# Scale and shift folded into the decoder's norms, and two biases moved, in a two-layer model on one core

### What is the reference?

```python
sa = attention(y, y, y, causal=True)
y = layernorm(y + sa, g1, beta1)       # (x - mu) * rsqrt(var + EPS) * gamma + beta
ca = attention(y, Z, Z, causal=False)
y = layernorm(y + ca, g2, beta2)
h = relu(y @ w1 + b1)
y = layernorm(y + h @ w2 + b2, g3, beta3)
```

```python
v = x @ Wv.T + bv
out = softmax(scores) @ v              # per head
return out @ Wo.T + bo
```

### What does the change do?

Three edits. The decoder's three norms are done by `normal_affine`: four tile instructions (subtract the mean, times the gain) are issued ahead of the wait for n_inv, and four behind the Newton step (times the inverse deviation, plus the shift). The third norm writes into X directly, with X as its shift; the row be3 is added to X ahead, in `decoder_sum`. The row bv is no longer added to Y: during the self attention TensorE transposes it, ScalarE copies it, TensorE multiplies it by WoT, and VectorE adds the product to the row bo. The addition of bo to X moves out of `result` to `add_bias`, for half 0 to the end of round 6 and for half 1 to round 9 behind the statistics of half 0.

```diff
 # TensorE, masked self attention
             for h in range(2):
+                if h == 0:
+                    pe.transpose(bank[4][:, 0:P], rcol("bv"), ident).then_inc(h_bvt, 1)
+                else:
+                    pe.wait_ge(h_bvc, 1)
+                    pe.matmul(bank[4][:, P:2 * P], slot(9)[:, 0:P], mcol("WoT"), start=True, stop=True).then_inc(h_bvo, 1)
                 idle((3, 8)[h], 5)
 # ScalarE
                 if h == 0:
                     copy_turned(spT(0))
+                    act.wait_ge(h_bvt, 1)
+                    act.activation(slot(9)[:, 0:P], bank[4][:, 0:P], ACT.Copy).then_inc(h_bvc, 1)
 # VectorE
+            def normal_affine(h, buf, n, g, dst, shift):
+                ts = range(h * HT, (h + 1) * HT)
+                hs = slice(h * HT, (h + 1) * HT)
+                dve.wait_ge(n_var, n)
+                v, r, w = ve[:, hs], ry[:, hs], rt[:, hs]
+                dve.tensor_scalar(v, mv[:, hs, 1], EPS, None, ALU.add)
+                for t in ts:
+                    last = dve.scalar_tensor_tensor(buf[:, t, :], buf[:, t, :], mv[:, t, 0:1], rcol(g), ALU.subtract, ALU.mult)
+                step(last)
+                dve.wait_ge(n_inv, n)
+                step(dve.tensor_tensor(w, r, r, ALU.mult))
+                step(dve.scalar_tensor_tensor(w, w, -0.5, v, ALU.mult, ALU.mult))
+                step(dve.scalar_tensor_tensor(r, w, 1.5, r, ALU.add, ALU.mult))
+                for t in ts:
+                    last = dve.scalar_tensor_tensor(dst[:, t, :], buf[:, t, :], ry[:, t:t + 1], shift(t), ALU.mult, ALU.add)
+                return last
-            def affine(h, buf, g, b):
...
             def norm1(h, n):
-                normal((h,), Y2, Y2, n, lambda h: affine(h, Y2, "g1", "be1").then_inc(tok_ready, 1))
+                normal_affine(h, Y2, n, "g1", Y2, lambda t: rcol("be1")).then_inc(tok_ready, 1)
...
             norm1(0, attended(0))
             var[1] = attended(1)
+            dve.wait_ge(h_bvo, 1)
+            dve.tensor_tensor(rcol("bo"), bank[4][:, P:2 * P], rcol("bo"), ALU.add).then_inc(h_bvx, 1)
...
                 step(dve.tensor_tensor(v, v, along("b2"), ALU.add))
+                xv = X[:, h * HT:(h + 1) * HT, :]
+                dve.tensor_tensor(xv, xv, along("be3"), ALU.add)
                 dve.wait_ge(f_out, h + 1)
...
             def decoder_end(h, n):
-                normal((h,), Y2, Y2, n, lambda h: step(affine(h, Y2, "g3", "be3")))
-                step(dve.tensor_tensor(half(X, h), half(Y2, h), half(X, h), ALU.add))
+                step(normal_affine(h, Y2, n, "g3", X, lambda t: X[:, t, :]))
                 return statistics((h,), X)
...
                 if g == 3:
                     dve.wait_ge(h_o, u + 1)
-                    v = Y[:, h * HT:(h + 1) * HT, :]
-                    dve.tensor_tensor(v, v, along("bv"), ALU.add).then_inc(tok_ready, 1)
-                    xv = X[:, h * HT:(h + 1) * HT, :]
-                    step(dve.tensor_tensor(xv, xv, along("bo"), ALU.add))
+                    dve.sem_inc(tok_ready, 1)
+
+            def add_bias(h):
+                xv = X[:, h * HT:(h + 1) * HT, :]
+                step(dve.tensor_tensor(xv, xv, along("bo"), ALU.add))
...
                 if u == 9:
                     var[0] = statistics((0,), X)
+                    add_bias(1)
...
                 if u >= 2:
                     result(u - 2)
+                if u == 6:
+                    add_bias(0)
```

More of the change, by code:

```diff
@@ L246, in build @@
         f_h, f_relu, f_out, f_sum = (sem("f_" + n) for n in ("h", "relu", "out", "sum"))
+        h_bvt, h_bvc, h_bvo, h_bvx = (sem("h_" + n) for n in ("bvt", "bvc", "bvo", "bvx"))
         h_w, h_zero, h_mask, strips_loaded, qk_loaded = (sem(n) for n in ("h_w", "h_zero", "h_mask", "strips_loaded", "qk_loaded"))
@@ L1356, in normal @@
                         after(h)
+            def normal_affine(h, buf, n, g, dst, shift):
[14 more added lines that the diff above has]
+                return last
             def along(name):
                 return rcol(name).rearrange("p (a h) -> p a h", a=1).to_broadcast([P, HT, D])
-            def affine(h, buf, g, b):
-                v = buf[:, h * HT:(h + 1) * HT, :]
-                step(dve.tensor_tensor(v, v, along(g), ALU.mult))
-                return dve.tensor_tensor(v, v, along(b), ALU.add)
             def cross(call, between=None):
@@ L1626, in norm1 @@
             def norm1(h, n):
-                normal((h,), Y2, Y2, n, lambda h: affine(h, Y2, "g1", "be1").then_inc(tok_ready, 1))
+                normal_affine(h, Y2, n, "g1", Y2, lambda t: rcol("be1")).then_inc(tok_ready, 1)
             def norm2(h, n):
-                normal((h,), Y2, Y2, n, lambda h: affine(h, Y2, "g2", "be2").then_inc(tok_ready, 1))
+                normal_affine(h, Y2, n, "g2", Y2, lambda t: rcol("be2")).then_inc(tok_ready, 1)
             norm1(0, attended(0))
             var[1] = attended(1)
+            dve.wait_ge(h_bvo, 1)
+            dve.tensor_tensor(rcol("bo"), bank[4][:, P:2 * P], rcol("bo"), ALU.add).then_inc(h_bvx, 1)
             def other_norms(t):
```

### Where does the old version spend its time?

The page is one execution under the profiler, slowest core; times in us unless marked ns, Lnnn a source line. Parts: engine busy times, 40 slices in busy tenths (PEclk is TensorE's granted clock), DMA queues, the critical chain, the costliest instruction groups (busy, mean ns, idle before and its releaser), DMA issues.

```text
span 527.6 us, 9075 instructions
## 1 busy us (share of the span) xinstructions
PE 458.9 (87%) x2968; PEld 331.0 (63%) x2968; DVE 414.4 (79%) x1002; ACT 310.4 (59%) x582; POOL 117.6 (22%) x116
## 2 busy tenths in 40 slices
PE   4684888999999999786888878999777999999996
PEld 3341456777777787452435667788765557777774
DVE  4389967677777776678886987999988788888885
ACT  4255136566776675441233589898652367777774
POOL 2011002012221220064000253335400022222320
PEclk9988799999999999997799989999888999999999
DMA  8971000111101100000010000000001011111101
GB/s 268 395 226 49 15 2 6 55 60 60 47 14 60 60 1 1 0 2 0 2 40 1 1 2 2 1 1 2 1 2 41 1 41 40 40 40 40 40 2 40
DMA packets 9014, 22.43 MB, mean 43 GB/s; under 512 B 2272, under 2 KB 4496, under 8 KB 8976
## 3 DMA queue, kind: packets, MB, share of 16 engines
q1 hardware_dynamic: 8976, 21.95, 12.4%
HBM read 21.42 MB, written 0.52 MB: 42 GB/s over the span
## 4 chain that ended last, share of the span: by engine, by line
PE 57%; DVE 25%; ACT 7%; issue 5%; DMA 3%; SPq 2%; DVEq 0%; ACTq 0%
PE pair L372 13%; PE pair L374 12%; PE pair L373 12%; DMA arena<-in_zT 3%; PE pair L753 2%; PE pair L774 2%; DVE st L1327 2%; PE pair L779 2%; DVE arena L1695 2%; PE turn L553 1%; DVE Y L1350 1%; PE turn L366 1%; PE turn L372 1%; PE pair L452 1%; DVE Y2b L1350 1%
## 5 line engine op out<-in xcount | busy, mean ns | idle before, releaser
L372 PE MATMUL pair<-yTh,wh 128*128 128x512 f32 x134 | 62.0, 463 | 3.3 <-ACT work L984 3.2
L1210 POOL TENSOR_TENSOR wl<-wraw,wh 128x512 fp32r<-128x512 f32 x24 | 31.1, 1297 | 110.5 <-ACT wh L917 110.5
L1153 ACT ACTIVATE work<-pair,vec 128x512 f32<-128x512 f32 x64 | 44.0, 688 | 19.9 <-PE pair L374 17.5
L1794 DVE TENSOR_TENSOR pair<-work,turn 128x512 f32<-128x512 f32 x64 | 44.4, 696 | 13.4 <-ACT work L1153 12.1
L373 PE MATMUL pair<-yTl,wh 128*128 128x512 f32 x134 | 52.9, 395 | 0.0
L374 PE MATMUL pair<-yTh,wl 128*128 128x512 f32 x134 | 52.8, 394 | 0.0
L1571 DVE TENSOR_TENSOR pair<-work,pair 128x512 f32<-128x512 f32 x48 | 33.3, 695 | 24.3 <-PE pair L374 20.6
L452 PE MATMUL pair<-g3b,zerob 128*128 128x512 bf16 x172 | 45.7, 406 | 7.5 <-POOL selb L1188 6.8
L984 ACT ACTIVATE work<-pair 128x512 f32<-128x512 f32 x64 | 38.3, 598 | 14.5 <-PE pair L374 13.9
L1008 ACT ACTIVATE ph<-pair 128x512 fp32r<-128x512 f32 x48 | 28.7, 599 | 22.9 <-DVE pair L1571 22.9
L372 PE MATMUL pair<-ph,wh 128*128 128x512 f32 x96 | 38.6, 402 | 2.7 <-DVE pl L1591 2.6
(11 more groups left out here) (289 smaller groups left out, 1175.6 us busy)
## 6 DMA issues: line engine op xcount, KB each, us to landing
wraw<-in_w SPq DMA_DIRECT2D x8, 768.0 KB, 4.3
arena<-in_zT SPq DMA_DIRECT2D x8, 514.0 KB, 10.9
wraw<-in_w SPq DMA_DIRECT2D x7, 512.0 KB, 3.2
arena<-in_z SPq DMA_DIRECT2D x6, 512.0 KB, 13.1
mat<-in_mat SPq DMA_DIRECT2D x1, 768.0 KB, 15.1
mat<-in_mat SPq DMA_DIRECT2D x48, 2.0 KB
row<-in_row SPq DMA_DIRECT2D x1, 576.0 KB, 15.3
mat<-in_mat SPq DMA_DIRECT2D x1, 520.0 KB, 15.4
```

Of the source, the lines that this page charges most:

```text
L372: pe.matmul(out, ah, bh, start=start, stop=False)
L1153: act.activation(act_out[q % 2], UP1[q % 4], ACT.Relu, bias=vec[:, bass.ds(at, 1)])\
L1210: pool.tensor_tensor(wl[k][:, cols], wraw[:, cols], wh[k][:, cols].bitcast(F32), ALU.subtract)\
L1794: dve.tensor_tensor(UP1[q % 4], act_out[q % 2], bank[h], ALU.mult).then_inc(m["mul"], 1)
```

### How long did it take before?

| what | value |
|---|---|
| median of three runs | 532.34 us (531.67 to 534.04) |
| the profiled execution | 529.39 us, span in the trace 527.6 us |
| TensorE matmul busy | 458.9 us (87%) |
| VectorE busy | 414.4 us (79%) |
| ScalarE busy | 310.4 us (59%) |
| GpSimd busy | 117.6 us (22%) |
| mean granted TensorE clock | 0.961 of full |

### What was predicted before the run?

The chain was read as 57% TensorE and 25% VectorE, passing work back and forth. Terms 0.85 + 0.4 + 0.5 + 1.5 + 3.6 - 0.05 = 6.8 us, off the median 532.34, gave 525.5 us; range 523.2 to 529.4.

### What happened to the run time?

The kernel now needs 1.1% less time.

The changed kernel takes 527.17 us (median of four runs, 526.3 to 528.45), the kernel before 533.19 (531.67 to 535.13) beside it: ratio 0.9887, with a 95% interval of 0.9845 to 0.9929. It is 1.1% faster. The profiled execution took 528.45 us, its span is 526.7.

What follows compares the result with a forecast made beforehand.

Steps and rivals of the forecast that it cites:

- norm2, half 0: Decoder's second norm, first half, at 267 us: on the chain, first pass runs beside ScalarE's work, 0.85 us less.
- norm1, half 1: Decoder's first norm, second half, at 251 us inside the cross attention: ScalarE already done, so 0.4 us gained.
- Last norm: Decoder's last norm, half 0: first pass fits in the wait for ScalarE; TensorE starts 1.5 us earlier (0.9 to 1.9).
- norm1, half 0: Decoder's first norm, first half, at 238 us beside GpSimd's two-input instructions: 0.5 us gained, between 0 and 1.1.
- The added projection: Values' bias through transpose, copy and matmul beside the masked attention: cost 0 to 0.3 us, taken as 0.
- Step 6: Attention step at 366 us without half 0's two bias additions: 10.2 us instead of 13.80, 3.6 less (1.4 to 4.0).
- add_bias(0): Half 0's output bias, one 0.7 us addition ending the following round, mostly covered by VectorE's wait: costs 0.05, up to 0.7.
- The biases of half 1: End of the attention, result turned at 405.51 us behind seven fillers: removing or moving these additions gains 0.
- Rival A: Attention step at 366 us paced by ScalarE or GpSimd: only 1.4 gained there, 4.6 in all, about 527.7 us; chance 0.17.
- Rival B: Decoder's norms give nothing, first pass collides with GpSimd or misses ScalarE's time: 3.55 left, about 528.8 us; chance 0.07.
- Rival D: Whole kernel: no change within what can be told, gains off the chain throughout, 532 us; chance 0.05.
- Rival C: Moved waits drop TensorE's clock to 1.2 GHz where it is the bound: 7 us lost, 533 and more; chance 0.05.

Runs made afterwards that it cites:

- The norms alone: Changed kernel with both bias edits undone, keeping the new norms and the third shift added ahead; ratio 0.9932 to the kernel before.
- the fillers in round 9: Changed kernel with six more filler matmuls on TensorE in round 9, ahead of turning the last weights; ratio 0.9875 to the kernel before.
- the split later: Changed kernel with GpSimd's subtractions that split the attention's weights waiting until norm2 of half 1 is done; ratio 0.9804 to the kernel before.

### Why was the prediction right, and where its terms were off?

525.5 us was forecast and 527.17 measured, within the range; as a difference, 6.8 was forecast and the two medians are 6.0 apart (533.19 in place of the 532.34 that the forecast started from). The mechanism was the one forecast. By its own steps:

- *norm2, half 0*, 0.85: measured 0.82. *norm1, half 1*, 0.4: 0.40 (3.28 to 2.88 up to the next maximum). *Last norm*, gain for TensorE 1.5: 1.46, with X 2.09 sooner (forecast 2.18) and the turn of Y straight behind the down projection. The norms alone gave 3.6 (1.9 to 5.3) where these terms add to 3.25.
- *norm1, half 0*, 0.5: measured 0.35. The forecast had the first passes end at 243.4, 5.55 us behind the first instruction; they ended 5.74 behind it (246.20), and then the steps ran free, as it said.
- *The added projection*, 0: nothing to be seen. The row's addition took 0.26 us and VectorE went on waiting for TensorE behind it; the decoder with the projection and the old norms is event for event that of the kernel before in its second profile.
- *Step 6*, 3.6: 13.80 to 10.19, 3.61. The term is exact against the profile it was read from, because 0.95 of the 13.80 was the clock, which the sum carried without naming it; against the second profile it is 2.66. The 13.8 came in two of three profiles with both additions in place, so the mean lies between.
- *add_bias(0)*, 0.05 with an upper end of 0.7: step 7 grew by 0.55. This is the term that was mis-sized most. It was priced unstretched (0.7); it came to stand beside GpSimd's sums of squares and took 1.79. GpSimd in the kernel after and in the one with only the output bias moved:

```profile
376.87 3.00 POOL L1268 TENSOR_TENSOR work<-work 128x512 f32<-128x512 f32 x2 [4.70 <-ACT work L1065]
```

```profile
380.78 2.95 POOL L1260 TENSOR_TENSOR work<-work 128x512 f32<-128x512 f32 x2 [4.72 <-ACT work L1057]
```

The first runs to 379.87 and the addition beside it began at 378.63; the second ends at 383.73, just as the addition there begins (383.74), and it took 0.69. It is the sign that the forecast named ("stretched to 1.5 us with the scores late behind it"), and one round later it is free.
- *The biases of half 1*, 0: right in the executions shown, where the fillers last 2.3 us and more; not right in general. When the clock is high they last 1.67 and the turn waits for VectorE. The three profiles with the high clock there (two of them with the fillers in round 9, one without) reach the gates in 25.8 us, 1.1 sooner. How much of that is the values' bias and how much the clock, no run here separates.
- Together the measured terms add to 0.82 + 0.40 + 0.35 + 1.46 + 3.61 - 0.55 = 6.1 us, where the two medians are 6.0 apart. That the two agree so closely is in part luck, because all terms are read against one profile of the kernel before. Its decoder (85.21) was the quickest of four with the old norms, the others took 88.2; against those the decoder's gain is 5.9 and not the 3.0 of these terms, and step 6 against the second profile gives 2.66 and not 3.61. A saving by a clock that falls less often in the decoder had no term in the prediction. The norms alone (1.9 to 5.3 us) can't tell how much it is in the mean.

Rival A (step paced by another engine) falls with step 6 at 10.19. Rival B (norms give nothing) falls with the norms alone at 0.9932, its interval below 1. Rival D falls with the ratio. Rival C had something in it: the clock did fall at times behind waits, but it falls in the unchanged kernel too, and in no run did it cost this kernel the 7 us that the rival needs.

The rule on rates has its answer too. By the Trainium skill, page "VectorE: DVE Perf Modes", section "The perf-mode tier table", whose figures are for 2048 elements, the two-tensor second pass should be dearer than the one-tensor scaling it replaces. Four of the former take 1.14 us here and four of the latter 1.12 in the earlier trace rows; at 128 columns no factor of two is to be seen in this kernel.

### What carries over to other kernels?

Before an instruction is moved or priced, look at what GpSimd does at its new place: the same addition was 0.69 us in one round and 1.79 in its neighbour (and 0.69 in that neighbour too, once it began when GpSimd had ended), and a norm was 2.97 or 7.51. Splitting a norm so that the part without the inverse deviation runs during ScalarE's root pays the wait that the timeline shows there, here 0.47 and most of 1.23 us; where no wait stands, only the saving in instructions is left (0.40 at the first norm of half 1). A stretch read from one profile holds its clock too; a second profile of the unchanged kernel, by event offsets, helps to tell it from the change. If the change also removes a wait behind which the clock sometimes falls, part of its gain comes only in some executions, and one pair of profiles does not show how much.

### What did the runs show of the hardware?

- Which VectorE instructions are held up beside GpSimd goes by their kind. At the first norm of the kernel after, with two-input GpSimd instructions back to back, the four two-input first passes took 3.94 us for 1.13, and a 4-column instruction 1.88 for 0.17; the statistics ahead of them, in the same place, were not stretched (0.38 for the aggregate). It is what the Trainium skill says on its page "SBUF — State Buffer", section "SBUF: two separate sides", as far as the two-input instructions go. The same passage names VectorE instructions in a two-port mode as well; whether the 4-column one, with one tensor input, ran in such a mode no run here shows. The lengths beside a burst are this trace's.
- In reverse, GpSimd's work was pushed back little at the first norm: the same two-instruction row took 2.23 us (243.56) after and 2.13 before. With the split later it was more: the 640-column subtraction took 1.76 us (277.60) in place of 1.32.
- The granted clock differs between executions of one program at the same instruction, behind waits of the same length (2.85 and 2.86 us): 0.69 and 0.42 us for the same four matmuls, from 0.8 us behind the end of the wait on. At the projection of the values, behind waits of 1.37 and 0.67 us, the same 128 matmuls took 2.77 us in one execution and 3.93 in another.
